# A batched attention block with the halves and additions moved ahead inside a period, and the second layernorm cut into eleven pieces

## The edit

ScalarE's high half stands ahead of a period's second exponential. On VectorE the low half and the addition into h stand ahead of the period's second maximum. The second layernorm of the image before is done in eleven pieces from pair 1, period 4 to pair 4, period 4: five for the moments of one tile each (the last together with the aggregation and the start of the reciprocal root), one for the first step of the root, one for its next two steps, three for normalising, one for the maximum. Behind the last image it is done at once, each tile's moments behind the next tile's addition.

```diff
@@ -780,11 +780,11 @@
                         save_half(2 * S - 1)
                     if p == 4:
                         save_half(2 * S)
-                    exponentials(N + 1)
                     if p == 1 and S + 2 < SLOTS:
                         hi_part(0, S + 2)
                     if p == 3 and S + 2 < SLOTS:
                         hi_part(1, S + 2)
+                    exponentials(N + 1)
                     if p == 4 and S + 1 < SLOTS:
                         move_rows(S + 1)
                     if reads[p]:
@@ -922,35 +922,44 @@
 
             NORM = 2 + 3 + 4 + 3 + 3
 
-            def row_stats(n, last_moments, between=lambda: None):
-
-                link = Ready(dve, norm_chain, NORM * n)
-                link(last_moments, wait=False)
-                between()
-                dve.wait_ge(norm_chain, NORM * n + 1)
+            y, vh, t, u = (rs[:, i, :] for i in range(4))
+
+            def row_moments(link):
                 v.memset(rs[:, 2, :], 0.0)
                 for j in range(TT):
                     ins = v.bn_aggr(bn2[:, j, :], bn6[:, j, :])
                 link(ins)
-                y, vh, t, u = (rs[:, i, :] for i in range(4))
-                var = bn2[:, :, 1]
-                link(v.tensor_scalar(u, var, LN_EPS, None, ALU.add))
+                link(v.tensor_scalar(u, bn2[:, :, 1], LN_EPS, None, ALU.add))
                 link(v.tensor_scalar(t.bitcast(U32), u.bitcast(U32), 1, None, ALU.logical_shift_right))
 
                 v.tensor_scalar(vh, u, 0.5, None, ALU.mult)
                 link(v.tensor_scalar(y.bitcast(I32), t.bitcast(I32), -1.0, 1597463007.0, ALU.mult, ALU.add))
+
+            def first_step(link):
                 link(v.tensor_tensor(t, y, y, ALU.mult))
                 link(v.tensor_tensor(t, t, vh, ALU.mult))
                 link(v.tensor_scalar(t, t, -1.0, 1.5, ALU.mult, ALU.add))
                 link(v.tensor_tensor(y, y, t, ALU.mult))
+
+            def next_steps(link):
                 for _ in range(2):
                     link(v.tensor_tensor(t, y, y, ALU.mult))
                     link(v.tensor_tensor(t, t, vh, ALU.mult))
                     link(v.scalar_tensor_tensor(y, t, 1.5, y, ALU.subtract, ALU.mult))
                 assert link.n == NORM
 
-            def normalise(dst, src, ready):
-                for j in range(TT):
+            def row_stats(n, last_moments, between=lambda: None):
+
+                link = Ready(dve, norm_chain, NORM * n)
+                link(last_moments, wait=False)
+                between()
+                dve.wait_ge(norm_chain, NORM * n + 1)
+                row_moments(link)
+                first_step(link)
+                next_steps(link)
+
+            def normalise(dst, src, ready, tiles=range(TT)):
+                for j in tiles:
                     v.tensor_scalar(dst[:, j, :], src(j), bn2[:, j, 0:1], rs[:, 0, j:j + 1], ALU.subtract, ALU.mult).then_inc(ready, 1)
 
             h_tile = lambda b, j: h_all[:, bass.ds(b * TT + j, 1), :].rearrange("p a d -> p (a d)")
@@ -1034,18 +1043,37 @@
                     dve.wait_ge(small_free, n_small["O", b, 0, i] + 1)
                 v.scalar_tensor_tensor(h2[:, i, :], small[:, 0:D], S_OUT, h2[:, i, :], ALU.mult, ALU.add).then_inc(small_free, 1)
 
-            def normalise2(b):
-                if b:
+            link2 = [Ready(dve, norm_chain, NORM * (B + b)) for b in range(B)]
+
+            def moments2(b, i):
+                dve.wait_ge(small_free, n_small["O", b, 1, i] + 1)
+                ins = v.bn_stats(bn6[:, i, :], h2[:, i, :])
+                if i == TT - 1:
+                    link2[b](ins)
+
+            def normalise2(b, tiles):
+                if b and 0 in tiles:
                     dve.wait_ge(small_full, n_small["L", b - 1, TT - 1] + 1)
-                dve.wait_ge(small_free, n_small["O", b, 1, TT - 1] + 1)
-                for i in range(TT):
-                    ins = v.bn_stats(bn6[:, i, :], h2[:, i, :])
-                row_stats(B + b, ins)
-                normalise(xn2, lambda j: h2[:, j, :], xn2_ready)
+                normalise(xn2, lambda j: h2[:, j, :], xn2_ready, tiles)
 
             def maximum2(b):
                 dve.wait_ge(xn2_ready, TT * (b + 1))
                 v.tensor_reduce(xmax[:, b:b + 1], xn2[:, :, :], op=ALU.max, axis=AX.XY, apply_absolute_value=True).then_inc(x2_max, 1)
+
+            def second_norm(b, s, p):
+
+                if (s, p) in ((1, 4), (2, 0), (2, 3), (3, 0), (3, 1)):
+                    moments2(b, ((1, 4), (2, 0), (2, 3), (3, 0), (3, 1)).index((s, p)))
+                if (s, p) == (3, 1):
+                    row_moments(link2[b])
+                if (s, p) == (3, 2):
+                    first_step(link2[b])
+                if (s, p) == (3, 4):
+                    next_steps(link2[b])
+                if s == 4 and p < 3:
+                    normalise2(b, ((0, 1), (2,), (3, 4))[p])
+                if (s, p) == (4, 4):
+                    maximum2(b)
 
             def dve_slot(S):
                 b, s = divmod(S, PAIRS)
@@ -1056,24 +1084,22 @@
                         maximum(*top_use(S, p, 0))
                     if p == 0 and S >= 2:
                         o_low(S - 2)
+                    if p == 1 and S + 2 < SLOTS:
+                        lo_part(0, S + 2)
                     if p == 2 and S:
                         invert_sums(S - 1)
+                    if p == 3 and S + 2 < SLOTS:
+                        lo_part(1, S + 2)
                     if p == 4 and S:
                         scale_output(S - 1)
+                    if outs[p]:
+                        add_output(*outs[p])
                     if top_use(S, p, 1):
                         maximum(*top_use(S, p, 1))
                     if p == 3 and S + 1 < SLOTS:
                         to_unit(S + 1)
-                    if outs[p]:
-                        add_output(*outs[p])
-                    if p == 1 and S + 2 < SLOTS:
-                        lo_part(0, S + 2)
-                    if p == 3 and S + 2 < SLOTS:
-                        lo_part(1, S + 2)
-                    if (s, p) == (3, 2) and b:
-                        normalise2(b - 1)
-                    if (s, p) == (4, 0) and b:
-                        maximum2(b - 1)
+                    if b:
+                        second_norm(b - 1, s, p)
 
             for S in range(2):
                 for wi in range(2):
@@ -1093,7 +1119,13 @@
             o_low(SLOTS - 1)
             for i in range(TT):
                 add_output(B - 1, 1, i)
-            normalise2(B - 1)
+                if i:
+                    moments2(B - 1, i - 1)
+            moments2(B - 1, TT - 1)
+            row_moments(link2[B - 1])
+            first_step(link2[B - 1])
+            next_steps(link2[B - 1])
+            normalise2(B - 1, range(TT))
             maximum2(B - 1)
 
 
```

More of the change, by code:

```diff
@@ L923, in _ @@
             NORM = 2 + 3 + 4 + 3 + 3
+            y, vh, t, u = (rs[:, i, :] for i in range(4))
+            def row_moments(link):
+                v.memset(rs[:, 2, :], 0.0)
+                for j in range(TT):
+                    ins = v.bn_aggr(bn2[:, j, :], bn6[:, j, :])
+                link(ins)
+                link(v.tensor_scalar(u, bn2[:, :, 1], LN_EPS, None, ALU.add))
+                link(v.tensor_scalar(t.bitcast(U32), u.bitcast(U32), 1, None, ALU.logical_shift_right))
+                v.tensor_scalar(vh, u, 0.5, None, ALU.mult)
+                link(v.tensor_scalar(y.bitcast(I32), t.bitcast(I32), -1.0, 1597463007.0, ALU.mult, ALU.add))
+            def first_step(link):
+                link(v.tensor_tensor(t, y, y, ALU.mult))
+                link(v.tensor_tensor(t, t, vh, ALU.mult))
+                link(v.tensor_scalar(t, t, -1.0, 1.5, ALU.mult, ALU.add))
+                link(v.tensor_tensor(y, y, t, ALU.mult))
+            def next_steps(link):
+                for _ in range(2):
+                    link(v.tensor_tensor(t, y, y, ALU.mult))
+                    link(v.tensor_tensor(t, t, vh, ALU.mult))
+                    link(v.scalar_tensor_tensor(y, t, 1.5, y, ALU.subtract, ALU.mult))
+                assert link.n == NORM
             def row_stats(n, last_moments, between=lambda: None):
@@ L930, in row_stats @@
                 dve.wait_ge(norm_chain, NORM * n + 1)
-                v.memset(rs[:, 2, :], 0.0)
-                for j in range(TT):
-                    ins = v.bn_aggr(bn2[:, j, :], bn6[:, j, :])
-                link(ins)
-                y, vh, t, u = (rs[:, i, :] for i in range(4))
-                var = bn2[:, :, 1]
-                link(v.tensor_scalar(u, var, LN_EPS, None, ALU.add))
[L938 to L950, removed]
-            def normalise(dst, src, ready):
-                for j in range(TT):
+                row_moments(link)
[3 more added lines that the diff above has]
+                for j in tiles:
```

## What the kernel has to compute

```python
h = concat([einsum('bhid,oi,od->bho', x, weighted_sum, weight), txt], axis=1)   # 8 x 640 x 256
h = h + attention(layernorm(h))        # Q, K, V with biases; softmax(Q K^T / 8) V; W_O, b_O
h = h + ffn(layernorm(h))              # tensor-wide scales: act_qdq takes max(abs(.)) of its whole input
```

## Baseline

| | |
|---|---|
| median of three runs | 2194.76 us |
| profiled execution, its own time | 2195.78 us |
| its span | 2194.1 us |
| TensorE busy | 1850.7 us (84%) |
| VectorE busy | 1472.7 us (67%) |
| ScalarE busy | 1028.2 us (47%) |
| GpSimd busy | 858.6 us (39%) |
| granted TensorE clock, mean | 0.947 |

### Profiler output for the unedited kernel

How to read it: one execution, slowest core, us unless ns; L and a number is a source line. 1 busy time by engine, 2 the same in 40 slices (tenths; PEclk the granted TensorE clock), 3 DMA queues, 4 the chain that set the end, 5 groups by cost and what they waited for, 6 DMA issues and landing times.

```text
span 2194.1 us, 41595 instructions
## 1 busy us (share of the span) xinstructions
PE 1850.7 (84%) x15836; PEld 1074.6 (49%) x15836; DVE 1472.7 (67%) x2123; ACT 1028.2 (47%) x1568; POOL 858.6 (39%) x589
## 2 busy tenths in 40 slices
PE   7886999989998999899899989998998978885059
PEld 6773444544554455455445544554554436653048
DVE  5674666666667666766666676667667636598986
ACT  2222555445444544454454445444544523497920
POOL 0132555445454554454454545544544530032000
PEclk9997999999999999999999999999999998998579
DMA  7340000001000100010010001000100100033633
GB/s 282 119 145 25 13 15 17 13 13 37 18 15 13 37 13 15 15 39 13 13 37 18 14 13 37 14 15 16 39 13 13 38 12 12 24 150 133 219 116 124
DMA packets 68493, 105.86 MB, mean 48 GB/s; under 512 B 11248, under 2 KB 51824, under 8 KB 68336
## 3 DMA queue, kind: packets, MB, share of 16 engines
q1 hardware_dynamic: 56224, 85.43, 12.4%
q10 hardware_dynamic: 10704, 12.99, 1.7%
q0 software_dynamic: 1408, 5.24, 0.7%
HBM read 51.52 MB, written 31.46 MB: 38 GB/s over the span
## 4 chain that ended last, share of the span: by engine, by line
PE 51%; issue 16%; DVE 15%; ACT 10%; POOL 7%; ACTq 0%; SPq 0%; DVEq 0%; DMA 0%; POOLq 0%
PE ps L523 13%; PE ps L536 13%; PE ps L485 7%; POOL psum_p L402 7%; PE ps L565 5%; PE ps L662 4%; ACT probs L730 4%; PE ps L556 4%; PE ps L506 3%; DVE nmax L998 2%; DVE QL L993 2%; ACT QH L735 2%; PE ps L431 2%; DVE nmax_all L1002 2%; ACT gq L830 2%
## 5 line engine op out<-in xcount | busy, mean ns | idle before, releaser
L730 ACT ACTIVATE probs<-ps,sc 128x640 f32<-128x640 f32 x640 | 509.4, 796 | 803.5 <-PE ps L523 801.6
L998 DVE TENSOR_REDUCE nmax<-ps 128x2 f32<-128x640 f32 x640 | 524.0, 819 | 493.7 <-PE ps L506 492.8
L402 POOL TENSOR_TENSOR psum_p<-psum_p,probs 128x640 f32<-128x640 f32 x384 | 593.0, 1544 | 360.1 <-ACT probs L730 358.5
L536 PE MATMUL ps<-probs,v_part 128*64 128x320 f32 x2560 | 422.9, 452 | 0.0
L402 POOL TENSOR_TENSOR psum_p<-probs 128x640 f32<-128x640 f32 x128 | 197.0, 1539 | 457.6 <-ACT probs L730 457.6
L506 PE MATMUL ps<-KH,QH 64*128 64x320 f16 x1280 | 195.4, 302 | 60.9 <-DVE nmax L998 59.9
L536 PEld LDWEIGHTS ps<-probs,v_part 128*64 128x64 f32 x2560 | 157.2, 137 | 167.7 <-issue 89.1
L523 PE MATMUL ps<-QH,KH 64*128 64x320 f16 x1280 | 200.1, 309 | 11.8 <-ACT probs L730 6.8
L523 PE MATMUL ps<-QL,KH 64*128 64x320 f16 x1280 | 193.5, 299 | 0.0
L523 PE MATMUL ps<-nm_row,unit 64*128 64x320 f16 x1280 | 193.2, 298 | 0.2 <-ACT nm_row L740 0.2
L523 PE MATMUL ps<-QH,KL 64*128 64x320 f16 x1280 | 193.3, 299 | 0.0
(11 more groups left out here) (179 smaller groups left out, 3061.5 us busy)
## 6 DMA issues: line engine op xcount, KB each, us to landing
inv_all<-inv SPq DMA_DIRECT2D x504, 40.0 KB, 1.9
xbuf<-x_t SPq DMA_DIRECT2D x32, 512.0 KB, 3.5
u_scratch<-ubuf SPq DMA_DIRECT2D x48, 320.0 KB, 2.2
uin<-u_scratch SPq DMA_DIRECT2D x30, 512.0 KB, 3.4
h_scratch<-h_all POOLq DMA_DIRECT2D x8, 640.0 KB, 3.9
h<-h_scratch SPq DMA_DIRECT2D x8, 640.0 KB, 4.3
h_scratch<-h SPq DMA_DIRECT2D x8, 640.0 KB, 3.5
hin<-h_scratch SPq DMA_DIRECT2D x10, 512.0 KB, 4.9
```

The costliest lines, as they stand in the source:

```text
L402: pool.tensor_tensor(dst, src, probs[:, N % RING, :, :], ALU.add).then_inc(sum_done, 1)
L536: last = mm(av[64 * h:64 * h + 64, :], v_part[S // 2 % 2][:, j, c:c + 64], probs[:, N % RING, h, :], start=j == 0, stop=j == TT - 1)
L730: fn(probs[:, N % RING, :, :], score, ACT.Exp, scale=S_SCORE).then_inc(prob_ready, 1)
L998: v.tensor_reduce(nmax[:, half, 2 * t:2 * t + 2], peak, op=ALU.max, axis=AX.X, negate=True).then_inc(top_free, 1)
```

## Forecast, written ahead of the run

TensorE was taken to set the pace of the attention stretch, nearly all the rest being waits on VectorE. Savings of 28 + 14 + 40 + 25 = 107 us, less 13, leave 94 us: 2101 us, between 2072 and 2132.

## Measured

Run time went down by 5.5%.

The changed kernel takes 2075.77 us (median; 2070.6 to 2076.31) against 2194.7 us: a ratio of 0.9452 with a 95% interval of 0.9436 to 0.9468, or 118.9 us less. The profiled execution took 2070.6 us, 5 us under the median, with a span of 2068.9 us.

A forecast was written before the change was run, and what follows sets the result against it.

The forecast's parts named there:

- the waits for the additions into h: In the attention stretch, TensorE's waits of 14.0 and 13.0 us for these additions nearly vanish: 25 us saved.
- The wait for KL: Left as it is, since the maximum and joining that now follow the subtraction are needed by the same transposes.
- new short waits: 13 us taken off the gain, since the second maximum comes up to 0.7 us later in periods 1 and 3.
- 7.06 us stall: TensorE's wait at the second layernorm block; cut up, some 3 us per image is left, 7 x 4 = 28 us saved.
- The low clock behind the stalls: 5.8 us at granted clock 0.50 after each layernorm stall; about two thirds of 20 us goes, 14 us saved.
- the QL wait: The next projection waits up to 0.8 us for the subtraction into QL; done earlier, the 39.8 us should go.
- The strongest objection: Delayed second maximum and exponential stop TensorE over a microsecond twice in each of 64 slots: about 2215 us; slower, chance 0.03.

## Review

### Why the prediction was right, and where its terms were off

The forecast was 2101 us with a range of 2072 to 2132; 2075.77 us lies inside, near the lower end. The gain was put at 94 us and is 119.

The main cause of the outcome: TensorE sets the pace of the attention stretch, and the change takes away most of its waits on VectorE: 103 us, net of 1.8 us of new waits on ScalarE, of the 119 us by which that stretch got shorter (1575 to 1456 us). The other 16 us are TensorE's busy time, in the main matmuls that no longer run at half clock behind the longest of these waits. Built up one by one, the parts measured as shares of the time before: the high half on ScalarE ahead of the second exponential, 0.9831 (some 37 us); with the low half ahead of the second maximum, 0.9733 (some 22 us more); with the additions into h too, 0.9602 (29 us more); with the layernorm cut as well, 0.9452 (33 us more). The order inside a period is thus nearly three quarters of the gain. The order alone (the layernorm left as one block) took 2111.84 us, and the cut alone (the old order inside a period) 2163.81 us, against about 2200 on that chip.

Point by point:

- QL is the low half of Q's projection; TensorE's next projection waits until VectorE has written it. The forecast let 39.8 us of these waits go. Right in kind, too small: the sum was read from 400 to 1760 us, which holds 53 of the 64 waits. Over all slots they were 47.7 us, and 46.5 of them went. The forecast named both instructions that hold QL up, the second exponential on ScalarE and the second maximum on VectorE, and did not divide between them. Moving ScalarE's high half alone took the listed wait down to 0.8 us: VectorE's idle time of 0.55 us in front of QL had been a wait for that high half. Moving only the low half, with the high half left late, made the kernel slower, 2432.57 us: VectorE then stands 2.93 us with the second maximum behind it.
- The forecast gave 25 us for the waits for the additions into h. 28.0 us went, and putting the additions in place lowered the ratio from 0.9733 to 0.9602, 29 us.
- The wait for KL, the low half of K's projection, was left as it is, since the transposes behind it also need the maximum and the joining of the maxima, which now come later. This step was a third right: 11.2 us went, and 4.1 us came back as waits for the joined maxima (nm_cols). A term of 7 us was left out.
- 13 us were taken off for new short waits, since the second maximum comes up to 0.7 us later. Too much: waits for probabilities grew by 1.8 us, those for nm_cols are in the point above, and the waits for maxima stayed at 60.1 us with the order alone (59.9 before). In a slot of the changed kernel without the layernorm the second maximum starts 0.51 us behind its tile's start after QL and 0.97 us after KL, where others start 0.34 us behind, and TensorE waits for neither.
- Of the 7.06 us stall at each second layernorm some 3 us were to be left. About right: in the image at 440 to 475 us five waits add up to 3.66 us, and 23.1 us went in all, where the forecast had 28.
- The low clock behind the stalls was put at 20 us, of which two thirds were to go, 14 us. The same matmuls, timed in both traces, took 5.63 us before and 3.13 us after, so it had cost some 2.5 us an image, 17.5 us in seven, and all of it went: with the cut alone the granted clock was 1.00 from 400 to 1600 us, where it had been 0.97 to 0.98. With the order alone the 7.10 us stall and the matmuls of 0.48 us behind it stayed. All in all 16.2 us of TensorE's busy time went.

So the mechanism held in every part but the KL wait. The terms that were mis-sized are the QL wait (39.8 us in the window, 46.5 us measured), the KL wait (0 us forecast, 7.1 measured) and the set-aside for new waits (13 us forecast, under 2 measured). These three make 25 us, the whole distance between 94 and 119; the smaller misses cancel.

The strongest objection, that the later second maximum and exponential would stop TensorE by more than a microsecond twice a slot and give 2215 us, did not come true; but a kernel with the low half moved and the high half left takes even more, 2432.57 us, with waits for maxima of 231.2 us in all.

What stays open: why the profiled execution of the changed kernel took 5 us less than the median of its runs (its mean granted clock was 0.961, that of the other three 0.959), and why the order alone takes 6.4 us off TensorE's busy time in the stretch (1426.15 to 1419.72).

### What to carry to other kernels

Where engines run in program order, an instruction that several others wait for belongs ahead of long instructions that nobody needs yet, and on every engine of its chain: moved on ScalarE first it gained 37 us, moved on VectorE alone it lost 232 us. When a sum of waits is read from a window of the trace, scale it to all repetitions before adding it up. A block of small instructions on a helper engine can stall the engine that sets the pace: here a block of 8.95 us made a wait of 7.06 us, with 5.8 us of matmuls at half clock behind it; cut into pieces between the maxima it cost 3.66 us of short waits in the image at 440 to 475 us, and no half clock.

### What the hardware showed beyond that

Small VectorE instructions that the forecast had taken as slow in themselves are slow by where they fall. In the kernel before, by the timeline of both engines (start us, us):

```profile
877.91 1.54 POOL L402 TENSOR_TENSOR psum_p<-probs 128x640 f32<-128x640 f32 x1 [3.56 <-ACT probs L730]
878.25 1.22 DVE L937 TENSOR_SCALAR rs<-bn 128x5 f32<-128x5 f32 x1
...
879.62 1.53 POOL L402 TENSOR_TENSOR psum_p<-psum_p,probs 128x640 f32<-128x640 f32 x1 [0.17 <-ACT probs L730]
879.71 1.46 DVE L940 TENSOR_SCALAR rs<-rs 128x5 f32<-128x5 f32 x1
```

GpSimd's additions end at 879.45 and 881.15 us; the two VectorE instructions on five elements that start inside them end at 879.47 and 881.17 us. With the cut alone the second of these took 0.17 us on average, and another on five elements (the last of the root's first step), which had taken 0.17 us, took 1.47 us. The Trainium skill, "SBUF — State Buffer", section "SBUF: two separate sides", says that VectorE and GpSimd share one pair of ports as an exclusive lock: a VectorE instruction in a two-port mode or with two inputs in SBUF needs it, and waits for the whole of a GpSimd instruction that started first. The ends above agree. No run took GpSimd's additions away or shows in which mode these instructions ran, so this is read from the timing only. It also fits that VectorE is busy for 44.4 us more in the changed kernel (1472.7 to 1517.1) with the same 2123 instructions: scaling the output (`o_norm`) took 1025 ns on average between 400 and 1600 us before and 1601 ns after. No run shows what that costs in time.

The clock can fall behind much shorter waits than 7 us. With the low half moved alone, the granted clock went from 1.00 to 0.50 after a stretch in which TensorE had been busy 3.02 of 4.70 us, with a single wait of 1.62 us at its end. In the changed kernel, with waits of 1.18, 0.55 and 0.96 us within 6 us, it stayed at 1.00.
